# Inner layer's chain placed earlier, V's products in their own attention, and new partitions for the stacked rows

**Profile.** One profiled execution on the slowest core, in us unless ns is written; L12 is line 12 of the kernel. 1 busy time (PEld: TensorE's weight loads), 2 busy tenths in 40 slices (PEclk: granted clock), 3 DMA queues, 4 the chain that ended last, 5 costly groups with the idle time before them and its releaser, 6 DMA issues. The chain is left out here.

```text
span 822.5 us, 13385 instructions
## 1 busy us (share of the span) xinstructions
PE 690.9 (84%) x4702; PEld 492.1 (60%) x4702; DVE 481.8 (59%) x1261; ACT 282.8 (34%) x467; POOL 183.3 (22%) x205
## 2 busy tenths in 40 slices
PE   5862469998999999899998999999899797699990
PEld 4750356565666656566665656666565555598870
DVE  2996335738366473846738465563846634577774
ACT  2110114233242423325243241524324041476661
POOL 0000531111220111122011220201211000467754
PEclk9995659999999999999999999999999978799996
DMA  2390842251522325042240605233040503622200
GB/s 90 103 322 11 290 69 60 60 95 36 90 53 52 72 48 109 23 90 53 53 98 22 129 2 90 54 66 65 2 90 2 91 15 128 214 64 93 95 25 10
DMA packets 56775, 64.50 MB, mean 78 GB/s; under 512 B 7390, under 2 KB 50115, under 8 KB 56456
## 3 DMA queue, kind: packets, MB, share of 16 engines
q1 hardware_dynamic: 43256, 44.92, 22.8%
q10 hardware_dynamic: 10512, 10.62, 5.8%
q0 software_dynamic: 2944, 8.13, 3.1%
HBM read 29.56 MB, written 9.31 MB: 47 GB/s over the span
## 5 line engine op out<-in xcount | busy, mean ns | idle before, releaser
L1362 DVE TENSOR_REDUCE a_nmax<-wide 128x4 f32<-128x1024 f32 x128 | 150.4, 1213 | 42.6 <-PE wide L982 41.9
L856 POOL TENSOR_TENSOR a_rstd<-a_var,nhalf 128x2 f32<-128x2 f32 x40 | 27.9, 696 | 468.4 <-DVE a_var L1327 468.4
L1213 ACT ACTIVATE a_E<-wide 128x1024 f32<-128x1024 f32 x128 | 124.4, 1019 | 22.8 <-PE wide L982 22.3
L1186 ACT ACTIVATE a_th<-bank 128x512 f32<-128x512 f32 x48 | 28.6, 597 | 197.8 <-PE bank L921 197.8
L133 PE MATMUL bank<-a_th,dw 128*128 128x256 f32 x320 | 86.7, 408 | 3.7 <-ACT a_th L1186 3.5
L133 PE MATMUL bank<-dw,a_th 128*128 128x256 f32 x320 | 82.2, 388 | 0.0
L982 PE MATMUL wide<-a_K,a_Q 48*128 48x256 f32 x512 | 63.9, 333 | 18.1 <-DVE a_nmax L1362 8.5
L133 PEld LDWEIGHTS bank<-a_th,dw 128*128 128x128 f32 x320 | 58.4, 196 | 22.9 <-ACT a_th L1186 9.7
L133 PEld LDWEIGHTS bank<-dw,a_th 128*128 128x128 f32 x320 | 57.2, 190 | 22.0 <-ACT a_th L1186 10.5
L982 PE MATMUL wide<-a_Q,a_K 50*128 50x256 f32 x512 | 61.0, 328 | 11.1 <-ACT a_E L1213 7.7
L971 PE MATMUL bank<-a_E,a_va 128*32 128x256 f32 x1024 | 69.4, 389 | 0.9 <-ACT a_E L1213 0.9
(11 more groups left out here) (274 smaller groups left out, 1146.5 us busy)
## 6 DMA issues: line engine op xcount, KB each, us to landing
a_K<-a_stage SPq DMA_DIRECT2D x64, 128.0 KB, 3.6
a_Q<-a_stage SPq DMA_DIRECT2D x64, 128.0 KB, 4.7
w<-in_w_dram SPq DMA_DIRECT2D x1, 4096.0 KB
a_K<-a_stage ACTq DMA_DIRECT2D x32, 128.0 KB, 3.0
a_Q<-a_stage ACTq DMA_DIRECT2D x32, 128.0 KB, 4.4
xc_d<-a_x SPq DMA_DIRECT2D x16, 256.0 KB, 4.2
m_w<-in_w_dram SPq DMA_DIRECT2D x8, 512.0 KB, 7.3
dw<-in_wall_dram SPq DMA_DIRECT2D x9, 256.0 KB, 4.6
```

The costliest lines, as they stand in the source:

```text
L856: pool.tensor_tensor(rstd[l][:, :], var[l][:, :], nhalf[:, 0:T], ALU.pow).then_inc(rs_ok[l].s, 1)
L1186: act.activation(halves(dst[l]), pT[l][:, :], ACT.Copy).then_inc(done[l].s, 1)
L1213: act.activation(Ex[g % 2][:, kt, :, :], pW[r % 2][:, :].rearrange("p (h s) -> p h s", h=4), ACT.Exp, scale=HD ** -0.5).then_inc(ex.s, 1)
L1362: dve.tensor_reduce(nmax[l][:, t, :].rearrange("p (h c q e) -> p h q c e", h=HALVES, c=C, q=2)[:, jj // 2, jj % 2, :, :], pW[r % 2][:, :]. ...
```

**Timings so far.**

- median of 3 runs: 824.83 us (824.42 to 829.65)
- profiled execution: 824.36 us, its span 822.5 us
- TensorE busy: 690.9 us, 84% of the span
- VectorE, ScalarE, GpSimd busy: 59%, 34%, 22%
- granted TensorE clock, mean: 0.942

**Task.**

```python
x = _layernorm(x + gate(x))                    # SSIM-like gate, channel gate, projection

q = x + pe; k = v = ctx + pe                   # attention 0: queries from x, keys and values from the context
attn = softmax(heads(q @ Wq.T) . heads(k @ Wk.T) / 4) . heads(v @ Wv.T)
y = _layer_norm(attn @ Wo.T + q, ln1_g, ln1_b)
y = _layer_norm(relu(y @ W1.T + b1) @ W2.T + b2 + y, ln2_g, ln2_b)
x = _layernorm(x + y)

qkv = x @ in_proj_w.T + in_proj_b              # attention 1: self-attention
h = softmax(heads(q) . heads(k) / 4) . heads(v)
x1 = _layernorm(x + h @ out_proj_w.T + out_proj_b, ln1_g, ln1_b)
x = _layernorm(x + _layernorm(x1 + moe(x1), ln2_g, ln2_b))   # top-1 of 8 experts of width 512
```

**Patch.** Steps of the chain from the inner layer to K and Q of attention 1 (and of the chain to attention 0) get earlier places; V's products for attention 1 and the addition of its bias leave "middle" and become steps 5 and 6 (TensorE) and 5 (VectorE) of "own", in the first half of the attention that uses them; some dummy products are left out; and the three stacked copies lie on even partitions, odd partitions and the 16 that follow, instead of every third partition.

```diff
--- before.py
+++ after.py
@@ -557,29 +557,30 @@
 
 
 FIRST, MIDDLE, LAST, TAIL = 16, 27, 10, 4
+V_STEP = 5
 ROUNDS = (H // 4) * T
 SWAP = ROUNDS
 END = 2 * ROUNDS
 AT_PE = {
-    "own": {0: 5.25, 1: 9.75, 2: 12.85, 3: 14.1, 4: 16.2},
+    "own": {0: 5.25, 1: 9.75, 2: 12.85, 3: 14.1, 4: 16.6, 5: 3.5, 6: 4.5},
     "tail": {0: 0, 2: 0},
-    "middle": {0: 0, 2: 0.5, 3: 0.75, 6: 1.5, 8: 4.75, 9: 6.25, 11: 8.75, 12: 9.75, 16: 16.7, 18: 16.7, 19: 16.95, 21: 16.95, 22: 16.95, 24: 16.95, 25: 16.95},
-    "last": {0: 0, 2: 0.25, 3: 2.25, 6: 7.25, 8: 14.7},
-    "first": {0: 2.5, 2: 3, 3: 4.25, 4: 5.75, 5: 6, 6: 8.25, 7: 10.75, 10: 15.45, 12: 16.95, 13: 16.95},
+    "middle": {0: 0, 2: 0.5, 3: 0.75, 6: 1.5, 8: 2.5, 9: 3.25, 11: 5.5, 12: 6.5, 16: 14.5, 18: 16.2, 19: 16.3, 21: 16.4, 22: 16.5},
+    "last": {0: 0, 2: 0.25, 3: 2.25, 6: 7.25, 8: 12.7},
+    "first": {0: 2.5, 2: 3, 3: 4.25, 4: 5.75, 5: 6, 6: 6.75, 7: 7.5, 10: 14.5, 12: 15.5, 13: 16.1},
 }
 AT_ACT = {
     "own": {0: 5.75, 1: 8.5},
     "tail": {},
-    "middle": {1: 0, 7: 2, 10: 7.25, 17: 14.95, 20: 16.45, 23: 16.95},
+    "middle": {1: 0, 7: 2, 10: 4.25, 17: 14.5, 20: 16.2, 23: 16.4},
     "last": {1: 0, 7: 7.5},
-    "first": {1: 1, 3: 4.75, 5: 6.25, 11: 15.45, 14: 16.95},
+    "first": {1: 1, 3: 4.75, 5: 6.25, 11: 14.5, 14: 16.1},
 }
 AT_DVE = {
-    "own": {0: 5, 1: 11.5, 2: 15.45, 3: 15.7, 4: 16.95},
+    "own": {0: 5, 1: 8.8, 2: 10, 3: 13, 4: 16.9, 5: 6.5},
     "tail": {1: 0, 3: 0},
-    "middle": {4: 0, 5: 0.25, 13: 12.2, 14: 14.45, 15: 16.2, 20: 16.7, 23: 16.95, 26: 16.95},
-    "last": {4: 1.75, 5: 4.75, 9: 16.7},
-    "first": {3: 5.75, 8: 11.5, 9: 12.25, 14: 16.95},
+    "middle": {4: 0, 5: 0.25, 13: 8.5, 14: 9, 15: 11, 20: 16.2, 23: 16.4},
+    "last": {4: 1.75, 5: 4.75, 9: 12.8},
+    "first": {3: 5.75, 8: 8.5, 9: 9.5, 14: 16.1},
 }
 AT_POOL = {
     "own": {},
@@ -589,7 +590,7 @@
     "first": {0: 4.75, 8: 8.7, 9: 16.95},
 }
 AT_SP = {
-    "own": {0: 1.5, 1: 11},
+    "own": {0: 1.5, 1: 9},
     "tail": {},
     "middle": {4: 0, 20: 11.7, 23: 13.95, 26: 16.45},
     "last": {5: 8.95},
@@ -597,8 +598,8 @@
 }
 
 FILL_TAIL = ((3, 2), (2, 3))
-FILL_START = ((1, 3), (0, 3))
-FILL_FIRST = ((5, 3), (3, 5))
+FILL_START = ((0, 0), (0, 0))
+FILL_FIRST = ((5, 1), (1, 0))
 FILL_SECOND = {1: 1, 2: 1, 3: 3}
 
 
@@ -728,7 +729,9 @@
 
 
         def third(c, m):
-            return slice(64 * c + m, 64 * c + m + 3 * (HD - 1) + 1, 3)
+            if m == 2:
+                return slice(64 * c + 2 * HD, 64 * c + 3 * HD)
+            return slice(64 * c + m, 64 * c + m + 2 * (HD - 1) + 1, 2)
 
         @block.sync
         def _(sp):
@@ -1026,6 +1029,13 @@
             def own(i, l, a, n):
                 if n < HALVES:
                     turn_maxima(i, l, a, n)
+                elif n >= V_STEP:
+                    if a == 1:
+                        pe.wait_ge(k_lo[l].s, k_lo[l].at(i, 1))
+                        t = n - V_STEP
+                        last = by_token(l, th, W_VB, pD[l], t)
+                        if t == T - 1:
+                            last.then_inc(mm_v[l].s, 1)
                 else:
                     values(i, l, a, n - HALVES)
 
@@ -1138,12 +1148,6 @@
                     by_feature(l, W_QB, pT[l], 0, False)
                 elif n == 22:
                     by_feature(l, W_QB, pT[l], 1, False).then_inc(mm_q[l].s, 1)
-                elif n == 24:
-
-                    pe.wait_ge(k_lo[l].s, k_lo[l].at(i, 1))
-                    by_token(l, th, W_VB, pD[l], 0)
-                elif n == 25:
-                    by_token(l, th, W_VB, pD[l], 1).then_inc(mm_v[l].s, 1)
 
             def last(i, l, n):
                 if n == 0:
@@ -1370,6 +1374,13 @@
             def own(i, l, a, n):
                 if n < HALVES:
                     maxima_lo(i, l, a, n)
+                elif n == V_STEP:
+                    if a == 1:
+                        dve.wait_ge(mm_v[l].s, mm_v[l].at(i, 1))
+                        dve.tensor_tensor(va[l][:, :, :, 0:HD],
+                                          pD[l][:, :].rearrange("p (t h d) -> p t h d", t=T, h=H),
+                                          rows[:, R_BV, :].rearrange("p (h d) -> p h d", h=H).unsqueeze(1
+                                              ).to_broadcast([P, T, H, HD]), AD).then_inc(va_b[l].s, 1)
                 else:
                     context(i, l, a, n - HALVES)
 
@@ -1440,12 +1451,6 @@
                     heads_lo(i, l, 1, pD, k_hi, 1, k_lo0, k_lo)
                 elif n == 23:
                     heads_lo(i, l, 0, pT, q_hi, 1, q_lo0, q_lo)
-                elif n == 26:
-                    dve.wait_ge(mm_v[l].s, mm_v[l].at(i, 1))
-                    dve.tensor_tensor(va[l][:, :, :, 0:HD],
-                                      pD[l][:, :].rearrange("p (t h d) -> p t h d", t=T, h=H),
-                                      rows[:, R_BV, :].rearrange("p (h d) -> p h d", h=H).unsqueeze(1
-                                          ).to_broadcast([P, T, H, HD]), AD).then_inc(va_b[l].s, 1)
 
             def last(i, l, n):
                 if n == 4:
```

**Predicted.** The prediction took TensorE's own instructions to set most of the time, about 32 of 34.5 us a pass. It kept 14 of 17.7 us from dummies, nothing for partitions: 824.8 - 14 = 811 us, range 797 to 824.

**After the run.** The edit cost 4.8% of the run time.

| | before | after |
|---|---|---|
| median | 825.03 us (824.42 to 830.39, 6 runs) | 865.87 us (859.77 to 869.68, 6 runs) |
| ratio, 95% interval | | 1.0475 (1.0439 to 1.0512): slower |
| profiled execution | 824.36 us, its span 822.5 us | 869.37 us, its span 867.6 us |
| granted TensorE clock, mean | 0.942 | 0.887 |
| TensorE busy | 690.9 us | 710.4 us, with 128 instructions fewer |

A forecast was written before the change was run, and what follows sets the result against it.

The forecast's parts named there:

- 14 of the 17.7 us are kept: Attention stage: of the 17.7 us ceiling for dummy instructions left out on TensorE, 14 us would be saved.
- The dummy products left out: TensorE, attention stage: 64 fewer dummy products, 128 of 344 instructions at 0.138 us each, worth at most 17.7 us.
- Q is finished about 2 us earlier: End of a middle pass: transposes ahead of the last scores and V behind let the stacks start about 2 us sooner.
- V's move: V leaves the end of a middle pass, where K, Q and V transposes take 1.89 us, for the first eight rounds.
- Nothing for the new partitions of the stacks: Stacked copies: no gain or loss counted, since their transfers carry the same bytes.
- The strongest way to the other side: Attention passes: unready data holds scores, clock falls below 1.00; 1 us in each of 16 passes, 841 us; slower: 0.10.

**Why the prediction was wrong.**

The forecast was 14 us less; the kernel took 865.9 us instead of 825.0, 41 us more. **The main cause is that the early places of the inner layer's chain and of the gate's projection bunch TensorE's products in the first rounds of a pass.** A pass has a first half (eight rounds of scores whose maxima VectorE takes) and a second half (eight rounds of transposed scores that ScalarE exponentiates), then an end up to the next pass's start. The bunching does two things. It holds up the scores that VectorE waits for. And it leaves a stretch around the border of the halves with little but scores and waits, in which the granted clock falls from 1.00 to 0.50, so that part of the second half runs at half speed in most passes (mean clock there 0.66 to 0.77 in 11 of 15).

The granted clock of 15 passes of the attention stage went from 0.99 to 0.90. With dummy products added in that stretch alone it was 0.99 again and the kernel took 846.7 us, so about 19 of the 41 us belong to the clock. The remaining 20 us or so stand at the clock of before. With the dummies of before in it, so that only the moves and the new partitions are left of the change, the kernel took 882.0 us against 826.3: the moves alone are enough. With V alone moved it took 836.1 us at the old clock, with the old partitions alone put back 871.0; with the chain early and V where it was before, 879.6 us, 33 us more than the kernel before with the fewer dummies alone (846.5).

Point by point:

- *"TensorE's own instructions set most of the time, and the rest are short waits"; so the moves pay for some dummies and some idle time, and what falls into the first eight rounds costs little: 14 of the 17.7 us are kept.* This was the step that failed: it put the price of the moves at 3.7 us net, and with the dummies of before they cost 56 us (882.0 against 826.3 us). It read a busy share of 32 in 34.5 us as a bound. In the first halves VectorE sets the pace (in one pass busy 12.13 of 12.79 us, TensorE 11.83); the prediction said that VectorE paces these rounds, but did not price it. TensorE's work of the layer was spread over the rounds in a way that kept VectorE fed. Bunched, it holds up scores: over 15 passes the waits between VectorE's reductions in a first half went from 2.2 to 30.9 us, and the first halves grew from 190.5 to 216.1 us. Nothing came off the second halves at the old clock either (138.2 us before, 151.4 us with the dummies in the gap).

- *The dummy products left out were worth up to 17.7 us, of which 14 would be kept.* In the kernel that was built this came out near: with them put back it took 882.0 us, so leaving them out saves 16 us there. But that is luck, since the reasoning does not hold in the schedule for which it was made: left out of the kernel before with nothing else changed, they made it take 846.5 us instead of 826.3, at a clock of 0.905 instead of 0.942. Their duration (0.138 us an instruction) is what they occupy, not what leaving them out saves. The worth of such a product hangs on its place and on the schedule around it.

- *Q is finished about 2 us earlier, and the first scores start that much sooner.* This was right in size. From the last scores of one middle pass to the first of the next it took 16.6 us before and 14.4 us after, and the ends of the passes fell from 111.2 to 82.4 us in sum. The gain forecast there was even too small; it was given back more than twice over in the halves.

- *V's move takes 1.9 us off the end of a middle pass.* It took off 1.5 us and bought nothing by itself. V had filled the wait for Q's transfer: with V alone moved, the first scores of a pass waited 2.1 us for Q where they had waited 0.8. It paid where the chain was early too: there, moving V was worth 14 us (879.6 to 865.9 us).

- *Nothing for the new partitions of the stacks.* Right as far as these runs can tell: with the old partitions the kernel after took 871.0 us (862.7 to 877.7), against 865.9 (859.8 to 869.7), and the waits for the stacked Q were 20.7 and 19.8 us.

- *The strongest way to the other side*: the moved products meet data that are not ready, TensorE holds its scores behind them, and with the dummies gone the clock falls below 1.00; 841 us, at a chance of 0.10 for slower. The direction was the right one and half of the mechanism: scores were held and the clock fell. But the moved products hardly waited for data (6.4 us of waits ahead of the layer's products in the whole kernel, 3.7 before); they delayed the scores by standing ahead of them. What grew was the wait of the maxima's transposes on TensorE for VectorE, which had itself been kept waiting (3.0 us before, 15.4 after, in the stretch from 142 to 640 us). Nor did the clock fall in the kernel after because the dummies were gone: with them back it stayed at 0.886. And it was priced at 1 us a pass, while a dip costs 3 to 4 us of a pass that holds it: pass (0, 0) took 34.3 us when the clock stayed up and 37.4 us when it did not, in the same run. The opening of the stage (granted clock 0.76 between 85 and 142 us, 40.6 of 57.2 us busy), which the prediction named, was a warning that deserved more than that chance.

The Trainium skill's page "TensorE: Matmul & The Clock Gate" says, under "What's actually happening", that the array's clock is throttled by default and that activity releases it. The runs agree: 160 dummy products added in the sparse stretch took the mean clock from 0.887 to 0.942. The same page of the Trainium skill says, under "A second HAM failure mode: psum-queue depth-cycling", that in another kernel small idles between groups of products came often enough to make the clock go back and forth. This case's trace agrees: no wait ahead of the dip at 206 us was longer than 1.32 us, and the clock still fell.

What stays open: the loss at the old clock in full. The first halves (+30.6 us with the gap filled, +25.6 us without) and the ends (-29 us) are measured. The 13 us of the second halves were not taken apart. In the passes (1, 1) and (0, 0) they are not the added dummies: the three of them whose second half kept the clock in the kernel after took 11.9 us there, against 10.1 to 10.9 before (the last pass apart) and 11.6 with the dummies. Which of the early places does the harm was not tested, nor the early chain alone with the dummies of before and V in its old place. And why the clock in the schedule of before hangs on a few dummy products in a pass was not settled.

**What to carry to other kernels.**

Ask of each stretch of a pass which engine is hardly idle there, not which is busiest on the whole: products moved into a stretch that VectorE paces delayed it here by standing ahead of the scores that it waits for, and the stretch that they were taken from became no shorter. Before moving TensorE's work or leaving dummy products out, look at what is left behind in the place it came from; if it is only short bursts between waits, reckon with the lower clock, which cost 3 to 4 us of a pass here. A product that stands while a transfer is waited for costs nothing there: moving V out of that place cost 11 us by itself, and was worth 14 us only with the transfer's own chain early too.

**What the runs showed of the hardware that was not expected.**

In the kernel after, the granted clock fell to 0.50 while TensorE was still busy some 60% of the time (4.81 of 8 us between 200 and 208 us) and no idle time exceeded 1.32 us. At the lower level 16 products with V took 1.93 us; at the full one, 1.07. Such dips recur in nearly every pass, but not in all: of the kernel after, passes (0, 0) with the same instructions took 37.4 us twice and 34.3 us once, which is also where most of its spread between runs (859.8 to 869.7 us) may come from; that last point was not tested.
